# A graph network kernel: its first stage's blocks worked in fours, and other orders at its start, its bridge and its tail

**Trace summary.** The page is one execution under the profiler, slowest core; times in us unless marked ns, Lnnn a source line. Parts: engine busy times, 40 slices in busy tenths (PEclk is TensorE's granted clock), DMA queues, the critical chain, the costliest instruction groups (busy, mean ns, idle before and its releaser), DMA issues.

```text
span 401.0 us, 3615 instructions
## 1 busy us (share of the span) xinstructions
PE 373.1 (93%) x1196; PEld 164.7 (41%) x1196; DVE 251.3 (63%) x477; ACT 276.0 (69%) x333; POOL 25.5 (6%) x31
## 2 busy tenths in 40 slices
PE   3999999999799599999999899998999999999990
PEld 1543333343344244444444344443444444444440
DVE  0055443215317899997889979999694855374064
ACT  2377597428857888999999999999996660401015
POOL 1000000100000000300000500003100003001012
PEclk9999999999999799999999999999999999999996
DMA  8999999999964102334425383230203339553003
GB/s 239 379 420 364 320 324 306 379 415 404 364 260 172 41 3 101 106 105 183 186 89 200 155 314 105 102 123 20 97 0 105 106 111 412 185 235 106 0 0 105
DMA packets 25197, 76.61 MB, mean 191 GB/s; under 512 B 2977, under 2 KB 9298, under 8 KB 19026
## 3 DMA queue, kind: packets, MB, share of 16 engines
q1 hardware_dynamic: 24018, 75.87, 51.8%
q10 hardware_dynamic: 1152, 0.43, 0.4%
HBM read 75.22 MB, written 1.07 MB: 190 GB/s over the span
## 4 chain that ended last, share of the span: by engine, by line
PE 43%; ACT 24%; DVE 14%; issue 9%; DMA 7%; SPq 2%; ACTq 0%; POOLq 0%; POOL 0%; DVEq 0%
PE ps L1980 13%; PE ps L1939 11%; ACT arena L832 10%; ACT arena L825 8%; PE ps L1793 8%; DMA ring<-in_adj 6%; DVE arena L1371 5%; PE ps L1815 4%; DVE arena L1357 3%; ACT arena L738 3%; PE ps L1954 1%; PE ps L1956 1%; DMA xT<-in_xT 1%; PE ps L1800 1%; SPq L434 1%
## 5 line engine op out<-in xcount | busy, mean ns | idle before, releaser
L1939 PE MATMUL ps<-arena 128*128 128x512 f32 x384 | 172.8, 602 | 7.0 <-ACT g_z L781 4.2
L1371 DVE TENSOR_TENSOR arena<-arena,ring 128x1536 f32<-128x1536 f32 x64 | 112.5, 1759 | 8.2 <-ACT arena L832 8.2
L1939 PEld LDWEIGHTS ps<-arena 128*128 128x128 f32 x384 | 73.2, 193 | 100.6 <-issue 90.1
L832 ACT ACTIVATE arena<-arena 128x1536 f32<-128x1536 f32 x64 | 94.9, 1483 | 10.9 <-DVE arena L1357 7.5
L825 ACT ACTIVATE arena<-arena,neg_depth 128x512 f32<-128x512 f32 x112 | 74.9, 711 | 9.2 <-PE ps L1939 9.1
L1980 PE MATMUL ps<-ring,supT 128*128 128x512 f32 x128 | 57.9, 592 | 0.0
L1357 DVE TENSOR_SCALAR arena<-arena,neg_depth 128x512 f32<-128x512 f32 x80 | 37.8, 490 | 12.6 <-PE ps L1939 12.4
L1793 PE MATMUL ps<-ring,x_nat 128*128 128x512 f32 x96 | 45.1, 607 | 0.0
L742 ACT ACTIVATE arena<-ring 128x2048 fp8e4<-128x2048 f32 x16 | 30.2, 1906 | 10.8 <-DVE ring L1138 10.7
L1980 PEld LDWEIGHTS ps<-ring,supT 128*128 128x128 f32 x128 | 23.9, 190 | 27.7 <-issue 27.7
L1141 DVE TENSOR_SCALAR arena<-ring 128x2048 bf16<-128x2048 f32 x16 | 19.6, 1227 | 18.1 <-PE ps L1804 17.9
(11 more groups left out here) (158 smaller groups left out, 282.1 us busy)
## 6 DMA issues: line engine op xcount, KB each, us to landing
ring<-in_adjT SPq DMA_DIRECT2D x48, 1024.0 KB, 6.8
ring<-in_adj SPq DMA_DIRECT2D x16, 1024.0 KB, 8.7
arena<-lse_rows SPq DMA_DIRECT2D x4, 768.0 KB, 6.1
xT<-in_xT SPq DMA_DIRECT2D x4, 256.0 KB, 5.9
arena<-in_diag_row SPq DMA_DIRECT2D x4, 256.0 KB, 6.3
x_nat<-in_x SPq DMA_DIRECT2D x1, 768.0 KB, 14.0
out<-arena SPq DMA_DIRECT2D x1, 512.0 KB, 3.3
x_nat<-in_x SPq DMA_DIRECT2D x1, 256.0 KB, 8.3
```

What stands on the lines that cost most here:

```text
L832: nc.scalar.activation(weights[:, b % ESLOT, :, :], weights[:, b % ESLOT, :, :], ACT.Exp, scale=-1.0).then_inc(S["exp_block"], 1)
L1371: V.tensor_tensor(weights[:, e, :, :], weights[:, e, :, :], adj_block.unsqueeze(1).broadcast_to([P, HEADS, BANK]), ALU.mult).then_inc(S["w ...
L1939: last = mm(ps[:, acc_bank(c), :], gat_x[:, j, h, :], weights[:, j % ESLOT, h, :], start=j == 0 and h == 0, stop=j == NB - 1 and h == HEAD ...
```

**Starting point.**

- median of 3 runs: 401.84 us (397.46 to 401.89)
- the profiled execution: 402.82 us, span 401.0 us
- busy: TensorE, VectorE, ScalarE: 373.1, 251.3, 276.0 us
- 0 to 26 us: projections: TensorE waits 6.1 us for the first piece of the features
- 26 to 79 us: sixteen row blocks: TensorE busy throughout
- 80 to 132 us: bridge: DMA at 365 to 412 GB/s in 80 to 110 us
- 132 to 275 us: main stage: VectorE and ScalarE take turns in the chain
- 275 to 389 us: TensorE busy throughout
- 389 to 401 us: tail: TensorE nearly idle

**Computes.**

```python
node_adj_norm = adj with a zero diagonal               # de = dn = diag(adj)
edge_output = _gru_cell(node_adj_norm @ x, x, edge_Wih, edge_Whh, edge_bih, edge_bhh)
def _gat_head(h, A, W, a):                             # three heads, their mean is edge_support
    hW = h @ W
    hp = (A > 0).astype(hW.dtype) @ hW
    hm = (A < 0).astype(hW.dtype) @ hW
    e_plus = leaky_relu(concat([hp, hm], 1) @ a, 0.2)[:, 0]
    e_minus = leaky_relu(concat([hm, hp], 1) @ a, 0.2)[:, 0]
    att = where(A > 0, e_plus[None, :], NEG_INF)
    att = where(A < 0, e_minus[None, :], att)
    return softmax(att, axis=1) * A @ hW
node_output = _gru_cell(edge_support, x, node_Wih, node_Whh, node_bih, node_bhh)
x1 = layernorm(x + de * edge_output + dn * node_output)
A = adj + eye
r = A.sum(1) ** -0.5
x2 = layernorm(x1 + (r[:, None] * A * r[None, :]) @ (x1 @ W.T + b))
```

**Change tried.**

- The masks of negatives go from two buffers in bf16 to four in 8 bits, in the same space. The row blocks go in fours: the feature sums of four blocks, then the mask products of the four.
- At the start, ten matmuls on a cleared buffer run ahead of the first projection and ScalarE runs one small operation early. The load of the heads' weights goes to ScalarE's queue, and two pieces of the features come ahead of the small loads. The projections of the scores come one group of four later.
- In the bridge, ScalarE's row sums and the four chunks of the edge cell are put in another order, among them: two row sums no longer stand ahead of the exponential of the terms, one tile's sums (13) go behind the store of the rows, the edge gates are split, and all of ScalarE's row sums and VectorE's edge steps move into the branch, in which chunk 2 of the edge cell goes into the first blocks of the main stage.
- In the first sixteen blocks of the main stage, every fourth block moves one clamp from VectorE to ScalarE.
- In the tail, the last layer's products are held in five pieces (three of 512 columns, two of 256) in place of four, each with its own bank; the variance takes two steps fewer.

The diff, cut (declarations, waits of the branch that isn't run, and helpers that only follow are left out):

```diff
@@ -29,6 +29,8 @@
 LEVELS = 10
+WARM_UP = 10
+NEG_SLOTS = 4
 STEP = 128.0
@@ -108,12 +110,14 @@
 CONV_BANKS = [3, 4, 5, 6]
-OUT_BANKS = [0, 1, 2, 7, 3]
+OUT_BANKS = [1, 2, 7, 3, 4]
+HALF = BANK // 2
 EARLY_CONV = 4
...
 GROUPS = [(0, 8), (8, 12), (12, 16)]
+SHIFT_BEHIND = [2, 4]
 VECTOR_TILES = 2
@@ -182,7 +186,7 @@
-    if b < NB:
+    if b < NB and b % 4 != 1:
         return HEADS - 1
@@ -283,7 +287,7 @@
         gat_x = at(9216, NB * per_block // TPC).rearrange("p (b h f) -> p b h f", b=NB, h=HEADS)
-        neg = at(15360, N).bitcast(BF16).rearrange("p (s n) -> p s n", s=2)
+        neg = at(15360, N).bitcast(FP8).rearrange("p (s n) -> p s n", s=NEG_SLOTS)
         spread_sel = at(17408, HEADS * P).rearrange("p (c m) -> p c m", c=HEADS)
@@ -409,12 +413,15 @@
             x_blocks = t["x"].rearrange("(b p) f -> p b f", p=P)
-            sp.dma_start(gatW[:, :, :], t["gat_W"].rearrange("h k f -> k h f")).then_inc(S["gat_in"], 16)
-            sp.dma_start(xT[:, 0:BANK], t["xT"][:, 0:BANK]).then_inc(xT_in[0], 16)
+            def load_features(c):
+                sp.dma_start(xT[:, c * BANK:(c + 1) * BANK], t["xT"][:, c * BANK:(c + 1) * BANK]).then_inc(xT_in[c], 16)
+
+            load_features(0)
+            load_features(1)
             for dst, src in prep_loads:
                 sp.dma_start(dst, src).then_inc(S["prep_in"], 16)
-            for c in range(1, NC):
-                sp.dma_start(xT[:, c * BANK:(c + 1) * BANK], t["xT"][:, c * BANK:(c + 1) * BANK]).then_inc(xT_in[c], 16)
+            load_features(2)
+            load_features(3)
             sp.dma_start(offdiag[:, :], t["offdiag"]).then_inc(S["offdiag_in"], 16)
@@ -713,25 +720,29 @@
+            act.dma_start(gatW[:, :, :], t["gat_W"].rearrange("h k f -> k h f")).then_inc(S["gat_in"], 16)
             for dst, src in const_loads:
                 act.dma_start(dst, src).then_inc(S["consts_in"], 16)
+            act.wait_ge(S["zeroed"], 1)
+            nc.scalar.activation(wa[:, 0:1], wa[:, 0:1], ACT.Copy)
             act.wait_ge(S["zeroed"], 3)
+
             def gat_rows(j):
...
-            for j in range(TPC):
+            for j in range(2 * TPC):
                 gat_rows(j)
...
                                  ps[:, 4, 0:6].rearrange("p (h s) -> p s h", s=2), ACT.Copy).then_inc(S["wa_ready"], 1)
-            for j in range(TPC, 2 * TPC):
+            for j in range(2 * TPC, 3 * TPC):
                 gat_rows(j)
             nc.scalar.activation(u_rows, ps[:, 5, :], ACT.Copy).then_inc(S["u_out"], 1)
-            for j in range(2 * TPC, NB):
+            for j in range(3 * TPC, NB):
                 gat_rows(j)
@@ -763,14 +774,14 @@
-            early_sums(0, 2)
             act.wait_ge(S["const_ready"], 3)
...
-            early_sums(2, 4)
-            act.wait_ge(S["ns_mm"], 1)
-            nc.scalar.activation(nsT[:, 0:BANK], ps[:, 0, :], ACT.Copy).then_inc(S["ns_early"], 1)
+            def first_rows_out():
+
+                act.wait_ge(S["ns_mm"], 1)
+                nc.scalar.activation(nsT[:, 0:BANK], ps[:, 0, :], ACT.Copy).then_inc(S["ns_early"], 1)
@@ -791,12 +802,6 @@
                 nc.scalar.activation(g_h[:, i % 2, :], g_r[:, i % 2, :], ACT.Tanh).then_inc(S["edge_cand"], 1)
-
-            early_sums(4, 5)
-            act.wait_ge(S["gate_ready"], 1)
-            edge_out(0)
-            edge_candidate(0)
-            early_sums(5, 8)
@@ -874,20 +879,29 @@
+                first_rows_out()
+                early_sums(0, 1)
+                act.wait_ge(S["gate_ready"], 1)
+                edge_out(0, "RHI")
+                early_sums(1, 2)
+                edge_candidate(0)
+                early_sums(2, 8)
                 sums_tile(12)
+                edge_out(0, "Z")
+                log_exp(0)
+                edge_out(1, "R")
+                log_exp(1)
+                edge_out(1, "HI")
+                lse_rows()
+                edge_out(1, "Z")
+                edge_candidate(1)
                 sums_tile(13)
-                edge_out(1, "R")
-                log_exp(0)
-                edge_out(1, "H")
-                log_exp(1)
-                edge_out(1, "IZ")
-                lse_rows()
-                edge_candidate(1)
-                edge_out(2)
+                edge_out(2, "RHI")
+                other_depths(0)
+                block_exp(0)
+                other_depths(1)
+                edge_out(2, "Z")
                 edge_candidate(2)
-                other_depths(0)
-                other_depths(1)
-                block_exp(0)
                 edge_out(3)
@@ -895,7 +909,7 @@
                         other_depths(b + LOOKAHEAD)
-                    if b == 3:
+                    if b == 5:
                         edge_candidate(3)
@@ -922,10 +936,9 @@
                 for n, (first, last) in enumerate(PIECES):
-                    c = first // TPC
-                    act.wait_ge(S["conv_out"], c + 1)
-                    nc.scalar.activation(outT[:, first * P:last * P],
-                                         ps[:, CONV_BANKS[c], first * P - c * BANK:last * P - c * BANK],
+                    act.wait_ge(S["conv_out"], n + 1)
+                    bank = CONV_BANKS[n] if n < NC else 0
+                    nc.scalar.activation(outT[:, first * P:last * P], ps[:, bank, 0:(last - first) * P],
                                          ACT.Copy).then_inc(S["outT_done"], 1)
@@ -1125,6 +1141,7 @@
+            V.memset(neg[:, 0, 0:BANK + P], 0.0).then_inc(S["warm_ready"], 1)
             V.memset(wa[:, :], 0.0).then_inc(S["zeroed"], 1)
@@ -1137,8 +1154,9 @@
                 dve.wait_ge(S["diag_zeroed"], jb + 1)
-                need(dve, S["mask_mm_done"], jb - 1)
-                V.tensor_scalar(neg[:, jb % 2, :], ring[:, k, :], 0.0, None, ALU.is_lt).then_inc(S["neg_ready"], 1)
+                need(dve, S["mask_mm_done"], jb - NEG_SLOTS + 1)
+                V.tensor_scalar(neg[:, jb % NEG_SLOTS, :], ring[:, k, :], 0.0, None, ALU.is_lt,
+                                saturate=False).then_inc(S["neg_ready"], 1)
@@ -1216,11 +1234,15 @@
-            def edge_mixed(i):
-
-                k, base, cols = i % 2, EDGE_OPS * i, slice(EDGE_CHUNKS[i] * BANK, (EDGE_CHUNKS[i] + 1) * BANK)
+            def edge_change(i):
+
+                k, cols = i % 2, slice(EDGE_CHUNKS[i] * BANK, (EDGE_CHUNKS[i] + 1) * BANK)
                 dve.wait_ge(S["edge_cand"], i + 1)
                 V.tensor_tensor(g_i[:, k, :], xT[:, cols], g_h[:, k, :], ALU.subtract).then_inc(S["edge_vec"], 1)
+
+            def edge_mixed(i):
+
+                k, base, cols = i % 2, EDGE_OPS * i, slice(EDGE_CHUNKS[i] * BANK, (EDGE_CHUNKS[i] + 1) * BANK)
                 dve.wait_ge(S["edge_read"], 4 * i + 4)
@@ -1228,9 +1250,6 @@
                                        op0=ALU.mult, op1=ALU.add).then_inc(S["edge_vec"], 1)
-
-            edge_gated(0)
-            edge_mixed(0)
@@ -1301,7 +1320,7 @@
                 dve.wait_ge(S[step], at + 3)
-                dve.wait_ge(S[moment], base + 2 if moment == "x1_moment" else base + 1)
+                dve.wait_ge(S[moment], base + 2)
                 V.tensor_scalar(var_, var_, EPS, None, ALU.add).then_inc(S[done], 1)
@@ -1341,9 +1360,15 @@
                                 ALU.subtract).then_inc(S["fin_moment"], 1)
+                V.scalar_tensor_tensor(out=var2[:, tiles], in0=stats2[:, tiles, 2], scalar=P * EPS, in1=stats2[:, tiles, 5],
+                                       op0=ALU.add, op1=ALU.add).then_inc(S["fin_moment"], 1)
                 dve.wait_ge(S["fin_moment"], 3 * n + 2)
-                variance(mean2[:, tiles], spread2[:, tiles], var2[:, tiles], stats2[:, tiles, 2], stats2[:, tiles, 5],
-                         "fin_moment", 3 * n + 2, "fin_step", 3 * n, "fin_var")
+                V.scalar_tensor_tensor(out=spread2[:, tiles], in0=spread2[:, tiles], scalar=0.25, in1=spread2[:, tiles],
+                                       op0=ALU.mult, op1=ALU.mult).then_inc(S["fin_step"], 1)
+                dve.wait_ge(S["fin_moment"], 3 * n + 3)
+                dve.wait_ge(S["fin_step"], n + 1)
+                V.scalar_tensor_tensor(out=var2[:, tiles], in0=var2[:, tiles], scalar=1.0 / P, in1=spread2[:, tiles],
+                                       op0=ALU.mult, op1=ALU.add).then_inc(S["fin_var"], 1)
@@ -1461,16 +1486,18 @@
+                edge_gated(0)
+                edge_change(0)
                 dve.wait_ge(S["level_split"], 1)
...
                 log_better()
+                edge_mixed(0)
                 edge_gated(1)
+                edge_change(1)
                 edge_mixed(1)
-                edge_gated(2)
-                edge_mixed(2)
                 depths(0)
@@ -1480,9 +1507,17 @@
                         norm_factors(c - 2, scale_chunk[:, :])
+                    if b == 0:
+                        edge_gated(2)
+                    if b == 1:
+                        edge_change(2)
                     if b == 2:
+                        edge_mixed(2)
```

(102 more changed lines are left out.)

**Estimate beforehand.** Each stretch had its own limit: TensorE at the start and in the row blocks, ScalarE's order in the bridge, tile normalising in the tail. Savings of 4 + 0 + 6 + 2 = 12 us gave 390 us, range 381 to 399.

**Effect.** New time over old: 1.029, so slower.

The changed kernel takes 410.94 us (median of 4 runs, 409.31 to 414.25), the kernel before in the same comparison 399.91 us. The ratio is 1.029, with a 95% interval of 1.019 to 1.039: slower, by about 11 us.

What follows compares the result with a forecast made beforehand.

Steps and rivals of the forecast that it cites:

- The start saves 4 us: Start, 6 to 20 us: ten matmuls ahead bring TensorE's projection rate forward; 4 us counted, as features still have to arrive.
- Fewer changes between sums and masks save 3 us, waiting costs 3, so nothing is counted: Row blocks: fewer changes may save 0.2 us a block, 3 us in all; late loads of the last four cost 3.
- Taking row sums out of the logarithm's way saves 8 us in the bridge: Bridge: ScalarE's order holds the logarithm; taking two row sums and edge chunks out of that way saves about 8 us.
- Chunk 2 inside the first blocks costs 2 us: First main-stage blocks: edge chunk 2 comes back there and costs some 2 us, the moved clamps included.
- The tail saves 2 us: Tail: half as many tiles behind the last product, one copy fewer and shorter arithmetic save 2 us.
- The strongest way to the other side: Row blocks and bridge: load bursts starve TensorE twice by 6.8 us, delay row sums, about 404 us; slower had 0.06.

**Why the prediction was wrong.**

The change was forecast to save 12 us, ending at 390 us. It took 410.94 where the kernel before took 399.91. **Three pieces of the new order cost what was lost: the bursts of the row blocks, the row sums put behind the branch, and a candidate put ahead of the second block's exponential. With these three taken back and the rest of the change kept, the kernel took 399.70 us.** That is as long as the kernel before, within 1% (ratio 1.005), so of the 12 us that were forecast nothing was left either. Point by point:

- *The start saves 4 us.* Right: the row blocks began at 22.38 us in place of 25.93, 3.55 us sooner. The projection's 32 records took 12.2 us in place of 17.2, which was the forecast's mechanism; no run left out the ten matmuls ahead of it alone. Another 2.3 us were won and lost, since VectorE, busy with the projections of the scores, cleared the first diagonal only at 21.95 us while TensorE waited.
- *Fewer changes between sums and masks save 3 us, waiting costs 3, so nothing is counted.* This step failed in size. The saving per block was as forecast (3.08 us a block in place of 3.32), but the loads of blocks 12 to 15 went out only at 59.82 us, behind the masks of block 8. TensorE waited 4.19 us where 3 us had been charged, the granted clock fell to 0.50, and the last four blocks' sums took 12.94 us in place of 10.50; behind a first wait of 2.29 us the first four had taken 12.18. The clock behind a wait, 4.1 us in these two places, wasn't in the sum. From its first sum to the next stage's sums the row stage took 57.6 us in place of 53.1, and the lead from the start was gone. With the blocks one by one and nothing else changed that next stage began 4.2 us sooner; with the other two pieces taken back as well, 3.1 us sooner. In pairs no wait at these blocks was left.
- *Taking row sums out of the logarithm's way saves 8 us in the bridge.* This step failed outright. In the kernel before ScalarE had itself stood idle for 0.47 us, for VectorE, ahead of the exponential of the terms, so the two row sums ahead of that held up nothing. All eight early row sums went behind the branch, and the first began at 99.53 us in place of 87.81. Each sum frees a slot for a load, so the loads came late (in 90 to 100 us the DMA moved 256 GB/s in place of 405), the load of tile 12 stood behind SyncE's own entry into the branch (5.17 us), the sum of that tile waited for it until 121.30 us, and the logarithm's exponential came at 123.78 us in place of 120.41. The forecast had moved work away from one wait without asking what the work released. With four of the sums ahead of the branch again the sums began at 89.49 us and the wait was gone, but alone this gave back only 3.8 us, because TensorE's entry into the branch then took 6.37 us in place of 3.58 and the gates behind it ran at half clock. From the next stage's first sums to the product of block 0 the bridge took 54.5 us before, 57.2 with the change and 53.2 with the three pieces taken back: so 1.3 us of the 8 were there.
- *Chunk 2 inside the first blocks costs 2 us.* From the product of block 0 to that of block 8 the changed kernel took 29.89 us in place of 24.33, 5.6 us more. With the second exponential ahead of the candidate (the edge cell's tanh) of that chunk it took 26.84, so at least 3.05 us are the order: ScalarE waited for VectorE, which had put the steps behind its first product, and VectorE then waited 4.38 us for ScalarE. The 2.5 us left are near the forecast by luck: they still hold a wait of VectorE of 1.32 us for the third exponential, behind the same candidate, and no run undid the moved clamps alone. A loop between two engines isn't priced by the work that is moved.
- *The tail saves 2 us.* Right, a little less: from the long run of the last layer's products (364.04 us before, 372.93 after) to the end took 36.96 us before and 35.47 after, 1.5 us.
- *The strongest way to the other side: bursts starve TensorE twice by 6.8 us and push back the row sums, 404 us.* The mechanism was there, with one starvation of 4.19 us and a slow clock behind two waits in place of 13.6 us of waiting. It wasn't the whole, and it got too small a chance.
- *A fourth cost, not in the forecast and still there with the three taken back:* TensorE's first gates now stood behind the branch. With the three pieces taken back it idled 6.30 us at the entry; with three of these gates ahead of the branch as well, 2.86 us, the bridge took 50.5 us, and the kernel took 397.22 us (ratio to before 0.995, not clear of 1).

Along the traces the lead and the loss against the kernel before read: 3.55 us ahead at the first sums, 0.9 behind at the end of the row blocks, 3.4 behind at the logarithm, 3.7 at block 0, 9.3 at block 8, 7.4 at the end. That the clock falls because TensorE idles is read from the rows' order in time; with the blocks one by one alone the clock stayed up behind the first wait, so a wait of 2.3 us doesn't always cost it, and no run set out to hold it up across a wait.

**What to carry to other kernels.**

Before moving work out of a critical engine's way, list what that work releases (slots, loads, buffers) and what then comes late. When one reorders several places at once, follow milestones through the trace, since a wait taken away alone can hand its gain to the next one. Buffers released four at a time, out of a ring of eight, left the reader waiting once for 4.19 us here; two at a time kept two thirds of the saving per block without that wait, though the whole program gained nothing from it, as other waits stood behind. Work that doesn't depend on a branch may stand ahead of it: three gates there ran inside the time that the entry takes anyway.

**What the runs showed of the hardware.**

- *The entry into a branch is not free, and took longer while the DMA was busy.* From its last feature sums to its first work behind the branch TensorE stood idle for 3.58 us (changed), 3.68 us (blocks one by one) and 3.59 us (second exponential first), with the DMA share at 0.28, 0.06 and 0.23, and for 6.37, 6.30 and 6.38 us in the three kernels that had a share of 1.03 to 1.06 (four sums ahead; the three pieces taken back; blocks in pairs). Where gates stood ahead of the branch the same stretch took 6.37 us (before) and 6.29 us (three gates ahead), with a share of 1.03 and 1.02, and the gates ran inside it. It isn't a wait for the decision: in the changed kernel VectorE had the flag ready at 94.63 us, TensorE's sequencer had read it by 95.3, and TensorE fell idle at 95.48. The stretches, in the changed kernel and in the one with the sums ahead:

```profile
95.50:99.00 3.50, 0.00 (x0) 0.00 (x0) 2.34 (x5) 0.00 (x0) 0.00 (x0) 1.00 0.28 86
```

```profile
96.30:102.60 6.30, 0.00 (x0) 0.00 (x0) 2.35 (x5) 2.72 (x4) 0.00 (x0) 0.89 1.03 417
```

  That the branch's instructions are fetched by the same DMA engines would explain it: the page lists queues of kind "instruction", and one of them moved 0.02 MB in 94 to 99.2 us of the changed kernel, as now and then elsewhere. No run tried it by itself.
- *A table load hidden.* In the kernel before, ScalarE's first copy in the chain carried a table load of 1.28 us at 7.80 us. In the changed kernel it begins at 5.89 us, before the first projection is out:

```profile
5.89 1.28 ACT L727 ACT_TABLE_LOAD   x1 [5.89 <-issue]
```

  The Trainium skill ("ScalarE: Activation LUTs", What ACT_TABLE_LOAD costs) gives 1283 ns for such a load, and both traces agree.
- *The same short wait doesn't always cost the clock.* The first wait of the row blocks was 2.28 or 2.29 us in each kernel. With the blocks one by one alone the granted clock stayed at 1.00 behind it (20 to 30 us); in the changed kernel it was 0.50 from 22.3 to 24 us. Behind the entry into the branch, too, it read 1.00 from 99 to 103 us in the changed kernel after 3.58 us idle, and 0.50 from 101 to 103 us after 3.59 us with the second exponential first.
- *The granted clock read 1.00 from 8 to 16 us in both traces, while the projections of the kernel before ran at half their later rate* (eight records in 5.19 us, then four in 1.29). Early in a trace the rate of the records tells more than that column.
